# One low half moved to GpSimd, the addition into x and the key pieces moved in a product-key stage

## The diff under test

Group 5 joins POOL_LOWS, so that GpSimd computes its low half, in slot 1 behind the factors of `right`. On GpSimd the pair sums go ahead of the low half of group 6. VectorE's addition of a finished tile into x stands directly behind the product of slot 5, where it stood behind `choose` and `right_hot`. Of the 16 pieces of output keys three move from the start-up into cycle 0, and ScalarE's first copy into A waits for eight pieces, that of the next tile for all.

```diff
-            POOL_LOWS = (0, 6, 7)
+            POOL_LOWS = (0, 5, 6, 7)
...
-                HIGHS = LOWS = {(-2, 2): 2, (-2, 3): 2, (-2, 4): 2, (-1, 0): 2, (-1, 1): 3, (-1, 2): 3, (-1, 3): 2}
+                HIGHS = LOWS = {(-2, 2): 2, (-2, 3): 3, (-1, 0): 2, (-1, 1): 1, (-1, 2): 2, (-1, 3): 3, (0, 3): 1, (0, 4): 2}
...
                                 right_high(c, 1)
+                            if s == 1 and has(t):
+                                low(t, 5)
                             if s == 2:
+                                if has(u):
+                                    sums(u)
                                 if has(t):
                                     low(t, 6)
-                                if has(u):
-                                    sums(u)
...
-                                if c == 0 and SPLIT_KEYS:
+                                if c < 2 and SPLIT_KEYS:
-                                    act.wait_ge(out_low, PIECES)
+                                    act.wait_ge(out_low, (c + 1) * PIECES // 2)
                                 copy_built(c, 0)
...
+                            if s == 5 and has(c - 1):
+                                add_x(c - 1)
                             if s == 5 and has(u):
                                 choose(u)
...
                                 halves(u)
-                            if s == 5 and has(c - 1):
-                                add_x(c - 1)
                             if has(t) and g not in POOL_LOWS:
                                 low(t, g)
```

## The program it belongs to

```python
q = (xn @ w_q.T).reshape(b, n, 2, h, kd).transpose(2, 0, 1, 3, 4)
sim = jnp.einsum('pbnhd,hkpd->pbnhk', q, keys)
s, i = jax.lax.top_k(sim, k)                     # k = 8, h = 8, 64 keys a side
all_scores = (s[0][..., :, None] + s[1][..., None, :]).reshape(b, n, h, k * k)
scores, pk = jax.lax.top_k(all_scores, k)
idx = jnp.take_along_axis(all_idx, pk, axis=-1)  # 64 of 4096 experts for a token
o = jnp.einsum('bnd,bnhkd->bnhk', inputs, key_in[idx])
o = jax.nn.gelu(o, approximate=False) * jax.nn.softmax(scores, axis=-1)
x = x + 0.5 * jnp.einsum('bnhk,bnhkd->bnd', o, key_out[idx])
```

## Where the time went without the edit

| what | value |
|---|---|
| median of the timed runs | 2487.09 us |
| profiled execution: time / span | 2497.93 / 2496.2 us |
| busy: PE, DVE, ACT, POOL | 87%, 83%, 59%, 54% |
| busy in 300 to 400 us: PE, DVE, ACT, POOL | 95.79, 95.13, 69.66, 80.04 us |
| granted TensorE clock, 100 to 200 us / 300 to 400 us | 0.78 / 1.00 |
| L616 (GpSimd, 16 a tile), first and second stage | x496, x240 |
| L607 (GpSimd) begins, two tiles in a row | 519.00 and 548.09 us |
| idle before L722 (PE) for L1077, 300 to 1000 us | 20.1 us in 24 waits |

### One profiled run, no edit

The page is one execution under the profiler, slowest core; times in us unless marked ns, Lnnn a source line. Parts: engine busy times, 40 slices in busy tenths (PEclk is TensorE's granted clock), DMA queues, the critical chain, the costliest instruction groups (busy, mean ns, idle before and its releaser), DMA issues. The chain is left out here.

```text
span 2496.2 us, 76303 instructions; the slowest of 8 cores (2478.4 to 2496.2 us)
## 1 busy us (share of the span) xinstructions
PE 2171.6 (87%) x31046; PEld 1620.0 (65%) x31046; DVE 2079.3 (83%) x6715; ACT 1470.5 (59%) x2414; POOL 1338.5 (54%) x1320
## 2 busy tenths in 40 slices
PE   4389999999999999966999976699999989779997
PEld 3178888888888888833565654588888884343333
DVE  7778999999999999548989937899999947759874
ACT  4656767677766776544656534577776641026772
POOL 2467788788888878611434321488887841011110
PEclk7689999999999999977999975799999999988999
DMA  8411000000000000010000007000000000021110
GB/s 221 135 38 74 7 8 9 7 7 7 7 7 7 9 7 3 2 60 0 1 1 1 1 5 221 8 16 15 15 7 7 3 3 1 22 88 41 41 26 10
DMA packets 62015, 71.64 MB, mean 29 GB/s; under 512 B 31264, under 2 KB 53856, under 8 KB 60256
## 3 DMA queue, kind: packets, MB, share of 16 engines
q1 hardware_dynamic: 60824, 65.18, 8.9%
q10 hardware_dynamic: 840, 1.57, 0.2%
HBM read 47.55 MB, written 19.19 MB: 27 GB/s over the span
## 5 line engine op out<-in xcount | busy, mean ns | idle before, releaser
L616 POOL TENSOR_SCALAR peer0b_left<-peer0b_iota,peer0b_ixT 128x128 f16<-128x128 f16 x496 | 456.0, 939 | 0.0
L722 PE MATMUL peer0b_psX<-peer_keyout,peer0b_GP 128*128 128x256 f16 x3072 | 379.3, 273 | 29.1 <-DVE all_x L1077 25.2
L702 PE MATMUL peer0b_psO<-peer_yTp,peer_keyin 128*128 128x128 f16 x6144 | 391.6, 221 | 12.0 <-issue 11.9
L702 PEld LDWEIGHTS peer0b_psO<-peer_yTp,peer_keyin 128*128 128x128 f16 x6144 | 363.2, 99 | 31.2 <-issue 13.3
L722 PEld LDWEIGHTS peer0b_psX<-peer_keyout,peer0b_GP 128*128 128x128 f16 x3072 | 290.0, 98 | 64.7 <-issue 34.5
L807 ACT ACTIVATE peer0b_GP<-peer0b_prod 128x512 f16<-128x512 f32 x256 | 161.0, 629 | 189.4 <-DVE peer0b_prod L909 189.2
L909 DVE TENSOR_TENSOR peer0b_prod<-peer0b_psO,peer0b_A 128x512 f32<-128x512 f32 x256 | 174.0, 680 | 72.8 <-ACT peer0b_psO L801 71.7
L616 POOL TENSOR_SCALAR peer1b_left<-peer1b_iota,peer1b_ixT 128x128 f16<-128x128 f16 x240 | 221.7, 943 | 0.0
L722 PE MATMUL peer1b_psX<-peer_keyout,peer1b_GP 128*128 128x256 f16 x1536 | 188.8, 273 | 13.4 <-DVE all_x L1077 12.4
L801 ACT ACTIVATE peer0b_psO<-peer0b_psO 128x512 f32<-128x512 f32 x256 | 148.0, 578 | 88.9 <-PE peer0b_psO L702 88.1
L702 PE MATMUL peer1b_psO<-peer_yTp,peer_keyin 128*128 128x128 f16 x3072 | 196.4, 221 | 2.9 <-issue 2.9
(11 more groups left out here) (439 smaller groups left out, 4908.8 us busy)
## 6 DMA issues: line engine op xcount, KB each, us to landing
peer_yTp<-yT_scratch SPq DMA_DIRECT2D x48, 128.0 KB, 2.1
all_x<-in_x SPq DMA_DIRECT2D x4, 1024.0 KB, 12.8
peer0a_raw<-in_key_inT SPq DMA_DIRECT2D x16, 256.0 KB, 5.4
yT_scratch<-peer0a_yTh SPq DMA_DIRECT2D x16, 256.0 KB, 5.2
peer0b_A<-in_key_out SPq DMA_DIRECT2D x16, 256.0 KB, 7.7
keys_scratch<-peer_keyin SPq DMA_DIRECT2D x2, 2048.0 KB, 9.8
keys_scratch<-peer_keyout SPq DMA_DIRECT2D x2, 2048.0 KB, 8.8
peer_keyin<-keys_scratch SPq DMA_DIRECT2D x2, 2048.0 KB, 13.5
```

What stands on the lines that cost most here:

```text
L616: ins = pool.tensor_scalar(left[:, 1, n, :], iota128[:], ixT[:, v % 2, n:n + 1], None, ALU.is_equal)
L702: mm = pe.matmul(bank(t, g)[:, j * P:(j + 1) * P], keyin[:, kp, at:at + P], yTp[:, t % RT, yp, h, :], start=(j == 0 and h == 0 and n == 0) ...
L722: mm = pe.matmul(psX[:, t % 2, :], GP[:, g % RING, gp, j * P:(j + 1) * P], keyout[:, kp, jj * D:(jj + 1) * D], start=(jj == 0 and n == 0), ...
```

## Timing with the edit

New time over old: 0.9949, so faster.

| | kernel before | kernel after |
|---|---|---|
| median of all timed runs of that job | 2489.23 us | 2474.39 us |
| ratio, 95% interval | 1 | 0.9949 [0.9938, 0.996] |
| spans of the cores in the profiled execution | 2478.4 to 2496.2 us | 2457.6 to 2470.5 us |
| busy from 300 to 1000 us: PE, DVE, POOL | 670.95, 665.79, 561.25 us | 676.53, 633.23, 579.71 us |
| period of a tile (median of the distances of L607) | 29.08 us | 28.63 us |

The kernel became 0.5% faster: about 12.7 us (0.0051 x 2489), with an interval of 10.0 to 15.4 us. Lines behind the diff's additions have moved by two (L909 is now L911, L1077 is L1079, L741 is L743).

What follows compares the result with a forecast made beforehand. The prediction took the loop closing each 29.09 us tile period (VectorE's one-hot, GpSimd's two products, TensorE's second build, ScalarE's gelu) as the bound: 21 us plus about 2 us saved, 2487 - 23 = 2464 us, range 2444 to 2480.

Steps and rivals of the forecast that it cites:

- The main cause: Product-key stages: VectorE's low half of group 5 holds up GpSimd's second product, 2.38 against 1.93 us, 0.45 us in the loop.
- The addition: Addition into x: moving it removes TensorE's wait (0.96, elsewhere 0.61 us), but TensorE waits again at the build; no gain summed.
- The failed step: the key pieces: Start-up, where ScalarE and GpSimd hold up the first build: three of sixteen key pieces leave it, about 2 us gained.
- The size of the main term: GpSimd's second product in the two product-key stages: 0.45 us saved in each of 46 tiles, 21 us.
- The opposite ways: Two rival outcomes in the product-key loop: VectorE stalled by the earlier addition, 2494 us; TensorE's wait setting the period, 2441 us.
- the earlier addition would stall VectorE by 0.6 us a tile: Rival: the addition waits on TensorE's last product inside the loop, 2487 + 46 x (0.6 - 0.45) = 2494 us, slower.
- TensorE's wait set the period: Rival: TensorE's wait, not the loop through GpSimd, sets the tile period; 2487 - 46 x 1.0 = 2441 us.

## Looking back

### Why the prediction held, and where it missed

**The main cause.** The forecast was that VectorE's low half of group 5 matters only because it holds up GpSimd's second product (L607) by 0.45 us, in a loop that sets a tile's period. That is the main cause of the measured 0.5%, together with a second limit, TensorE's wait for the addition at combine of group 0, that moving the addition removes. L607 fell from 2.38 to 1.93 us, the period from 29.08 to 28.63 us, and 42 steady periods gave 18.5 us in the profiled executions. It is shown by a kernel in which VectorE kept every operation, with the addition moved and the low half issued two products later, and with the key pieces left alone: the same period of 28.63 us, middle value 2475.1 us against 2474.1 us of the kernel after (ratio to the kernel before in its own job 0.9912 [0.9876, 0.9948]). Relieving VectorE was not what paid: its idle time in front of the product of group 0 only grew, from 0.92 to 2.02 us in the kernel after and to 1.22 us in that one.

The mechanism in this case's records: the low half reads two operands from SBUF; issued at 517.98 while GpSimd's first product ran to 519.05, it took 1.62 us, where the other low halves took 0.68 to 0.81, and the operation of GpSimd behind it took 0.45 us more. The forecast let the low half end with GpSimd's first product. It ended at 519.60, 0.55 us later, and by these times it is this overlap that held the second product up. The Trainium skill, page "SBUF — State Buffer", section "Who interferes with whom", says that a VectorE instruction with two SBUF inputs contends with a GpSimd instruction that reads SBUF, by an exclusive lock, and that one with at most one SBUF input, outside the modes that use two ports, does not contend. The traces agree with both halves: the low half delayed L607 (2.38 against 1.93 us) and, when issued later, the pair sums (1.52 against 1.07 us), while the product, which reads one operand from PSUM, took 0.66 to 0.69 us in every tile and group, whatever GpSimd did beside it.

**The addition.** The forecast was that moving it only turns TensorE's wait into another one at the build, and keeps TensorE from becoming the limit. Both are shown. Alone it left the period at 29.08 us (ratio 1.0021 [1.0009, 1.0032]) and moved 20.1 us of waits at combine of group 0 to 23.1 us at the build. Without it, with the low half alone on GpSimd, the period stopped at 28.94 us, with 21.3 us of waits for the addition. So the move is needed for 0.31 of the 0.45 us, though it gives nothing by itself. The forecast named this role and gave it no price. I had then expected the whole gain from the low half alone; that kernel took 2480.3 us in two runs, against 2491.4 us for the kernel before and 2474.1 us for the kernel after.

**The failed step: the key pieces.** The forecast was "about 2 us because three of sixteen key pieces leave the start-up". The first L607 did come 3.7 us earlier (127.15 to 123.44 us), but the second came 34.6 us behind it instead of 29.2, and at the fifth tile the kernel was 1.7 us late. The pieces came back as a new wait in the first tile: combine of group 0 waited 4.51 us for GpSimd, and the sixteen left factors behind it began late. With all sixteen pieces in the start-up again, and the rest as changed, the second L607 came 29.1 us behind the first, and the ratio was 0.9918 [0.9902, 0.9934] instead of 0.9949 [0.9938, 0.996], in two jobs (middle values 2471.5 and 2474.1 us). The gain of 2 us is refuted by this; that the pieces cost time in all is likely but not sure, since the mean spans of the two profiled executions are equal. I had priced what left the start-up and not what the pieces hold up where they went.

**The size of the main term.** The sum used 46 x 0.45 = 21 us. Of the 47 distances between L607 of 48 tiles, those of the steady stretches (27 and 15) gave 11.1 and 7.4 us, 0.41 and 0.49 each. The first four gave nothing in sum: with the pieces put back, the fifth L607 came at 253.5 us against 253.0 before. These tiles run at a lower clock (0.78 granted from 100 to 200 us); that this is the reason is not shown. With the start's loss the traces account for 16.8 us; the timed interval is 10.0 to 15.4 us. The rest, 1 to 7 us, is not explained: the timed figure is that of the slowest of eight cores, and the runs with the pieces put back gave 0.0082 x 2491 = 20 us. The forecast of 2464 us was 10 us too low, 2 us of it because it started from 2487 us where the kernel before measured 2489, and the measured 2474.4 us lay inside its range. Of the 23 us that it forecast, 12.7 came.

**The opposite ways.** That the earlier addition would stall VectorE by 0.6 us a tile did not happen: it ran at once behind the product (508.36 us, no idle time). That TensorE's wait set the period, for 2441 us, is refuted by the kernel with the addition moved and nothing else: its period stayed at 29.08 us.

### What to carry to other kernels

When two engines are both 95% busy, look for the loops that close a period, and price a change by what it takes from each of them; here two loops lay 0.14 us apart (periods of 29.08 and 28.94 us), and a part that gave nothing alone was needed for two thirds of the gain. An operation that disturbs a neighbour can be moved in its own engine's order before it is given to another engine. Work moved out of a start-up must be priced at the place where it goes, by what stands behind it in that engine's order.

### What the runs showed of the hardware

A VectorE operation with two operands in SBUF, waiting beside a running GpSimd operation, was served ahead of GpSimd's next one, which seems to have been ready too, as its record begins where the first one ends (519.00). This repeated in tile after tile: before, L607 took about 2.38 us in 336 of the 384 tiles of all cores and about 1.93 in the other 48, and after it took about 1.93 us in all 384. So the 0.45 us can be read off and moved like any other term.

The left factors show the same thing more often. One of them (L616) took 0.60 us at the least, 0.71 at the median and 2.11 at the most. On the slowest core of the kernel before, 93 of the 94 that took over 1.6 us had VectorE's one-hot of the left factors (L935, two operands, 1.21 us) running beside them, and none of the 304 that took under 0.62 us had.
